# Projection work dealt to the attention batches in single contraction steps, and softmax reciprocals moved to VectorE

## The edit

- A projection unit (8 contraction steps; 1 for the norm and bias units) may now be cut after any contraction step. `spread_pair` and `spread_out` deal the steps to batches so that each batch has the same modelled time. A norm or bias unit has a batch between it and the unit whose result it reads.
- Sums of exponentials are grouped inside a block (`SUMS`), each group two batches behind its scores and always at the end of a batch; a single last step of a block makes a group of its own. The number of groups per pair stays 36.
- ScalarE no longer does `Ln` and `Exp(-x)` on the sums; VectorE does two `reciprocal` instructions of 64x512, one batch after it has added up the sums, and scales the block one batch after that.
- In the stage ahead of the loop the units go round four banks (`pf0`, `pf1`, `av`, `sm`) and not two; their order changes there.

```diff
--- before.py
+++ after.py
@@ -116,14 +116,6 @@
     return STEP[k][2] == LEN[STEP[k][1]] - 1
 
 
-def opens(k):
-    return is_first(k) or (STEP[k][2] == 1)
-
-
-def closes(k):
-    return is_last(k) or is_last(k + 1)
-
-
 def block_of(k):
     return NJ * STEP[k][0] + STEP[k][1]
 
@@ -140,51 +132,149 @@
 
 
 
-def pair_pieces(p, v_units):
+SUMS = [[] for _ in range(NBATCH + 2)]
+SUM_GROUP, _groups = {}, 0
+for _k in range(NSTEP):
+    if is_first(_k):
+        _ks = list(range(_k, _k + LEN[STEP[_k][1]]))
+        for _i in range(0, len(_ks), 2):
+            _group = _ks[_i:_i + 2]
+            SUM_GROUP.update({_s: _groups for _s in _group})
+            SUMS[_group[-1] // 2 + 2].append(_group)
+            _groups += 1
+
+
+def parts(unit):
+    return 1 if unit[0] in ("n", "b") else EC
+
+
+def time_of(unit):
+    return 0.109 if unit[0] == "v" else 0.216
+
+
+def pair_units(p):
 
     kq = [("k", p, g) for g in range(8)] + [("q", p, g) for g in range(NJ)]
-    v_units = list(v_units)
-    out, owed = [], None
+    out = []
     for i, u in enumerate(kq):
-        out += [[(u, 0)], [(u, 1)]]
-        if owed:
-            out[-1].append((owed, None))
-        owed = ("n", p, i // 4) if i % 4 == 3 else None
-        if v_units:
-            out.append([(v_units.pop(0), None)])
-            if owed:
-                out[-1].append((owed, None))
-                owed = None
-    if owed:
-        out.append([(owed, None)])
-    out.append([(u, None) for u in v_units[:1]] + [(("b", p, 0), None)])
-    out += [[(u, None)] for u in v_units[1:]]
-    return out
-
-
-
-STRIPS = True
-MORE = [3, 5, 11, 20, 22, 30]
-LESS = [0, 7, 13, 17, 25, 29, 31, 33]
-FIRST = pair_pieces(0, [("v", 0, c) for c in range(NT)])
+        out.append(u)
+        if i % 4 == 3:
+            out.append(("n", p, i // 4))
+    return out + [("b", p, 0)]
+
+
+def base_time(b):
+    return 1.16 + 0.216 * len(SUMS[b])
+
+
+def spread_pair(p, v_units):
+
+    batches = range(PB * p, PB * (p + 1))
+    queue, v_units = pair_units(p + 1), list(v_units)
+    n_kq, n_v = len(queue), len(v_units)
+    todo = sum(parts(u) * time_of(u) for u in queue + v_units)
+    after, open_unit = batches[0], None
+    for b in batches:
+        left = sum(base_time(x) for x in batches if x >= b)
+        room = (left + todo) / (batches[-1] - b + 1) - base_time(b)
+        if not n_v:
+            room = max(room, todo / max(1, batches[-4] - b))
+        last, ended = b == batches[-1], False
+        while queue or v_units or open_unit:
+            if open_unit is None:
+                head = queue[0] if queue else None
+                small = head is not None and head[0] in ("n", "b")
+                if small and (b >= after or last):
+                    FILL[b].append((queue.pop(0), 0, 1))
+                    todo -= 0.216
+                    after = b + 1
+                    room -= 0.216
+                    if ended and not last:
+                        break
+                    continue
+                behind = head is not None and not small and \
+                    1.0 - len(queue) / n_kq <= 1.12 * (1.0 - len(v_units) / max(1, n_v)) + 0.04
+                if head is not None and not small and (behind or not v_units):
+                    open_unit = [queue.pop(0), 0]
+                elif v_units:
+                    open_unit = [v_units.pop(0), 0]
+                else:
+                    break
+            u, lo = open_unit
+            n = parts(u) - lo if last else min(parts(u) - lo, max(0, round(room / time_of(u))))
+            if n == 0:
+                break
+            FILL[b].append((u, lo, lo + n))
+            room -= n * time_of(u)
+            todo -= n * time_of(u)
+            open_unit[1] += n
+            if open_unit[1] == parts(u):
+                if u[0] in ("k", "q"):
+                    after = b + 1
+                open_unit, ended = None, True
+    assert not queue and not v_units and open_unit is None
+
+
+def spread_out(units, batches, starts):
+
+    units, open_unit = list(units), None
+    todo = sum(parts(u) * time_of(u) for u in units)
+    for b in batches:
+        left = sum(base_time(x) for x in batches if x >= b)
+        room = (left + todo) / (batches[-1] - b + 1) - base_time(b)
+        last = b == batches[-1]
+        while units or open_unit:
+            if open_unit is None:
+                if b < starts[units[0][1]]:
+                    break
+                open_unit = [units.pop(0), 0]
+            u, lo = open_unit
+            n = parts(u) - lo if last else min(parts(u) - lo, max(0, round(room / time_of(u))))
+            if n == 0:
+                break
+            FILL[b].append((u, lo, lo + n))
+            room -= n * time_of(u)
+            todo -= n * time_of(u)
+            open_unit[1] += n
+            if open_unit[1] == parts(u):
+                open_unit = None
+    assert not units and open_unit is None
+
+
+FIRST = []
+_v = [("v", 0, c) for c in range(NT)]
+for _u in pair_units(0):
+    if _u[0] in ("n", "b"):
+        FIRST += [_v.pop(0), _v.pop(0)]
+    FIRST.append(_u)
+    if _u[0] in ("k", "q"):
+        FIRST.append(_v.pop(0))
+FIRST += _v
+FIRST = [(_u, 0, parts(_u)) for _u in FIRST]
+
 FILL = [[] for _ in range(NBATCH)]
 for _p in range(NP - 1):
-    _v = [("v", _p // 2 + 1, c) for c in range(16 * (_p % 2), 16 * (_p % 2) + 16)] if _p < 6 else []
-    _pieces = pair_pieces(_p + 1, _v)
-    _slots = sorted(list(range(PB)) + MORE) if _v else [b for b in range(PB) if b not in LESS]
-    for _b, _piece in zip(_slots, _pieces, strict=True):
-        FILL[PB * _p + _b] += _piece
-for _q, _at in ((0, 8), (1, 16), (2, 26)):
-    for _e in range(EC if _q < 2 else EC - 3):
-        FILL[PB * (NP - 1) + _at + _e].append((("o", _q, _e), None))
-LATE = [(("o", 2, _e), None) for _e in range(EC - 3, EC)]
-END = [(("o", 3, _e), None) for _e in range(EC)]
+    spread_pair(_p, [("v", _p // 2 + 1, c) for c in range(16 * (_p % 2), 16 * (_p % 2) + 16)]
+                if _p < 6 else [])
+STRIPS = True
+END_B = PB * (NP - 1)
+spread_out([("o", q, e) for q in range(3) for e in range(EC)][:3 * EC - 3],
+           range(END_B + 7, NBATCH), [END_B + 7, END_B + 13, END_B + 24])
+LATE = [(("o", 2, _e), 0, EC) for _e in range(EC - 3, EC)]
+END = [(("o", 3, _e), 0, EC) for _e in range(EC)]
 
 UNIT = {}
-for _piece in FIRST + FILL + [LATE, END]:
-    for _u, _half in _piece:
-        if _half in (None, 1):
-            UNIT[_u] = len(UNIT)
+for _u, _lo, _hi in FIRST + [x for f in FILL for x in f] + LATE + END:
+    if _hi == parts(_u):
+        UNIT[_u] = len(UNIT)
+N_FIRST = len(FIRST)
+BANK, BEFORE, _last = [], [], {}
+for _n in range(len(UNIT)):
+    _bank = _n % 4 if _n < N_FIRST else _n % 2
+    BANK.append(_bank)
+    BEFORE.append(_last.get(_bank))
+    _last[_bank] = _n
+
 
 def kq_ready(p):
     return 1 + max(UNIT[("k", p, 7)], UNIT[("q", p, NJ - 1)])
@@ -316,6 +406,7 @@
         gate = [sc[0][:, 0:512], sc[1][:, 0:512], av[:]]
         up = [sc[0][:, 512:1024], sc[1][:, 512:1024], sm[:]]
         turned = [pf[i][:].bitcast(BF16) for i in range(2)]
+        bank = [pf[0], pf[1], av, sm]
 
...
@@ -488,35 +578,35 @@
                                            start=(hc == 0), stop=(hc == HC - 1))
                     mm.then_inc(down_done, 1)
 
-                def fill(unit, half, strips):
+                def fill(unit, lo, hi, strips):
                     n = UNIT[unit]
-                    dst = pf[n % 2]
+                    dst = bank[BANK[n]]
                     lanes = [slice(32 * t, 32 * t + 32) for t in range(4)] if strips else [slice(0, 128)]
-                    if half in (None, 0) and n >= 2:
-                        tensor.wait_ge(fill_read, n - 1)
+                    if lo == 0 and BEFORE[n] is not None:
+                        tensor.wait_ge(fill_read, BEFORE[n] + 1)
+                    if lo == 0 and n == 2:
+                        tensor.wait_ge(g_done, 4 * EC)
                     if unit[0] in ("k", "q"):
                         _, p, g = unit
-                        if half == 0:
+                        if lo == 0:
                             if n == 0:
                                 tensor.wait_ge(turn_read, NT)
                             tensor.wait_ge(wqk_landed, 16 * (p + 1))
                         first = 0 if unit[0] == "k" else E
-                        for ec in range(4 * half, 4 * half + 4):
+                        for ec in range(lo, hi):
                             for lane in lanes:
                                 at0 = first + ec * 128
                                 mm = tensor.matmul(dst[lane, :], wqk[:, at0 + lane.start:at0 + lane.stop],
                                                    xn_group(g)[:, ec, :], start=(ec == 0), stop=(ec == EC - 1))
-                        if half == 1:
-                            mm.then_inc(fill_full, 1)
                     elif unit[0] == "v":
                         _, duo, c = unit
```

(124 more changed lines are left out.)

## The program it belongs to

```python
def _layernorm(x, axis=-1, eps=1e-5):
    ...
def _L0_attn_ref(x, Wq, Wk, Wv, Wo):          # 16 heads of 64, S = 4096, E = 1024
    pos = cosine_positional_encoding(S, DIM_HEAD)
    ...
    q = split_heads(x @ Wq) + pos[None, None]
    k = split_heads(x @ Wk) + pos[None, None]
    v = split_heads(x @ Wv)
    scores = jnp.einsum('bhqd,bhkd->bhqk', q, k) * DIM_K ** (-0.5)
    causal_mask = jnp.triu(jnp.ones((S, S), dtype=bool), k=1)
    m_inf = -jnp.finfo(scores.dtype).max
    scores = jnp.where(causal_mask[None, None], m_inf, scores)
    attn = jax.nn.softmax(scores, axis=-1)
    out = jnp.einsum('bhqk,bhkd->bhqd', attn, v)
    out = out.transpose(0, 2, 1, 3).reshape(B, S, E)
    return out @ Wo
def _L0_ffn_ref(x, w_gate, w_up, w_down):     # hidden size 3072, int weights / 127
    ...
    gate = jnp.einsum('bsd,hd->bsh', x, wg)
    up = jnp.einsum('bsd,hd->bsh', x, wu)
    h = jax.nn.silu(gate) * up
    return jnp.einsum('bsh,dh->bsd', h, wd)

x = L0_attn_x                                 # (4, 4096, 1024) f32
xn = _layernorm(x, axis=-1)
s = _L0_attn_ref(xn, Wq, Wk, Wv, Wo)
g = _silu(_L0_ffn_ref(xn, w_gate, w_up, w_down))
x = x + s * g
```

## Where the time went without the edit

| | |
|---|---|
| time before, median of 3 runs | 1418.47 us (1417.57 to 1420.9) |
| the profiled execution's own time | 1421.62 us |
| its span on the slowest core | 1420.1 us |
| TensorE matmul busy (PE) | 1271.7 us, 90% |
| ScalarE busy (ACT) | 735.7 us, 52% |
| VectorE busy (DVE) | 594.8 us, 42% |
| granted TensorE clock, the 8 cores | 0.986 to 0.990 |

### Profiler output for the unedited kernel

How to read it: one execution, slowest core, us unless ns; L and a number is a source line. 1 busy time by engine, 2 the same in 40 slices (tenths; PEclk the granted TensorE clock), 3 DMA queues, 4 the chain that set the end, 5 groups by cost and what they waited for, 6 DMA issues and landing times.

```text
span 1420.1 us, 37253 instructions; the slowest of 8 cores (1409.3 to 1420.1 us)
## 1 busy us (share of the span) xinstructions
PE 1271.7 (90%) x14677; PEld 596.6 (42%) x14677; DVE 594.8 (42%) x1211; ACT 735.7 (52%) x802; POOL 36.7 (3%) x62
## 2 busy tenths in 40 slices
PE   3899999999999999998989898889889887887797
PEld 1444444444444444643434444444444343332332
DVE  5736546453311113543443433543434434334445
ACT  1322122221111110088788787878788887887561
POOL 1000000000000000000000000000000000000000
PEclk9999999999999999999999999999999999998999
DMA  9344343342434432110100100000001000035976
GB/s 250 110 60 89 45 90 70 65 66 39 67 72 93 95 75 45 16 17 3 18 2 3 32 3 17 3 3 17 3 2 18 2 2 17 2 78 141 196 184 177
DMA packets 31303, 81.17 MB, mean 57 GB/s; under 512 B 3744, under 2 KB 3872, under 8 KB 31008
## 3 DMA queue, kind: packets, MB, share of 16 engines
q0 software_dynamic: 7520, 28.31, 13.3%
q1 hardware_dynamic: 23184, 50.37, 13.3%
q10 hardware_dynamic: 432, 0.10, 0.0%
HBM read 90.31 MB, written 16.78 MB: 75 GB/s over the span
## 4 chain that ended last, share of the span: by engine, by line
PE 70%; ACT 12%; issue 11%; DVE 4%; DMA 1%; ACTq 0%; DVEq 0%; POOL 0%; SPq 0%; POOLq 0%
PE sc L462 15%; ACT ex L678 9%; PE pf L507 9%; PE sc L486 8%; PE sc L553 7%; PE pf L516 6%; PE av L573 5%; PE pf L540 4%; PE av L462 4%; PE sm L462 4%; PE av L486 4%; PE sm L593 3%; ACT rs L668 2%; DVE den L845 1%; DMA wgu<-wgu 1%
## 5 line engine op out<-in xcount | busy, mean ns | idle before, releaser
L678 ACT ACTIVATE ex<-sc,bias 128x1024 bf16<-128x1024 f32 x544 | 576.6, 1110 | 217.3 <-PE sc L553 213.9
L553 PE MATMUL sc<-qq,kk 64*128 64x512 bf16 (+3 forms) x1280 | 190.3, 353 | 56.6 <-ACT ex L678 55.6
L462 PE MATMUL sc<-xn,wgu 128*128 128x512 bf16 x1024 | 229.1, 381 | 7.2 <-ACT xn L630 4.0
L507 PE MATMUL pf<-xn,wqk_s 128*32 128x512 bf16 (+1 forms) x2784 | 202.5, 389 | 5.2 <-DVE vv L787 3.5
L573 PE MATMUL av<-ex,vv 128*32 128x512 bf16 (+3 forms) x2560 | 177.1, 353 | 12.9 <-DVE ex L828 10.9
L462 PEld LDWEIGHTS sc<-xn,wgu 128*128 128x128 bf16 x1024 | 99.9, 98 | 126.8 <-issue 10.6
L516 PE MATMUL pf<-wv,xn 128*32 128x256 bf16 (+1 forms) x3328 | 134.3, 274 | 4.7 <-DVE vv L787 3.8
L593 PE MATMUL sm<-ex,ones_s 128*32 128x512 bf16 (+3 forms) x1280 | 115.7, 353 | 23.6 <-DVE den L847 22.4
L553 PEld LDWEIGHTS sc<-qq,kk 64*128 64x128 bf16 x1280 | 53.6, 93 | 196.3 <-issue 192.4
L647 ACT ACTIVATE tg<-sc 128x512 f32<-128x512 f32 x64 | 38.2, 597 | 162.9 <-PE sc L462 162.9
L486 PE MATMUL sc<-h,wd 128*128 128x512 bf16 x528 | 115.8, 379 | 0.0
(11 more groups left out here) (67 smaller groups left out, 892.3 us busy)
## 6 DMA issues: line engine op xcount, KB each, us to landing
wgu<-wgu POOLq DMA_DIRECT2D x24, 512.0 KB, 6.5
xo<-x_own SPq DMA_DIRECT2D x16, 512.0 KB, 16.5
xr<-x_oth SPq DMA_DIRECT2D x16, 512.0 KB, 5.7
g_spill<-ag SPq DMA_DIRECT2D x32, 256.0 KB, 3.6
gs<-g_spill SPq DMA_DIRECT2D x32, 256.0 KB, 8.8
xs<-x_t SPq DMA_DIRECT2D x32, 256.0 KB, 9.6
out_t<-os SPq DMA_DIRECT2D x32, 256.0 KB, 8.0
wd<-wd POOLq DMA_DIRECT2D x8, 768.0 KB, 8.4
```

The costliest lines, as they stand in the source:

```text
L462: mm = tensor.matmul(dst, wgu[hc % 4][:, first + ec * 128:first + (ec + 1) * 128], xn_group(q)[:, ec, :], start=(ec == 0), stop=(ec == EC ...
L507: mm = tensor.matmul(dst[lane, :], wqk[:, at0 + lane.start:at0 + lane.stop], xn_group(g)[:, ec, :], start=(ec == 0), stop=(ec == EC - 1))
L553: mm = tensor.matmul(sc[k % 2][:, hd * 512 + c0:hd * 512 + c0 + w], kk[p % 2][hd * 64:(hd + 1) * 64, slot * 128:(slot + 1) * 128], qq[p % ...
L678: scalar.activation(ex[k % 8][:], sc[k % 2][:], AF.Exp, scale=SM, bias=bias[:, NJ * p + j:NJ * p + j + 1]).then_inc(exp_done, 1)
```

## A guess before measuring

The prediction took TensorE's own list, broken by waits, as the attention loop's limit. Gains of 50 us against 32 us lost to reciprocals on VectorE left minus 18 us: 1400 us, range 1355 to 1440.

## On the chip

Run time went up by 4.4%.

The changed kernel takes 1480.2 us (median of 4 runs, 1479.2 to 1483.7) against 1418.6 us: 1.0436 times the time before, 95% interval 1.0415 to 1.0458, some 62 us slower.

The account below looks back on a forecast made before the run.

Parts of the forecast that it names:

- 3 us for a reciprocal: On VectorE in the attention loop: a guessed 3 us per reciprocal, shutting VectorE for 6 us a block, over two batches.
- 1 us a block, 32 us: TensorE held by the mask of a pair's first block and by fill banks waiting to be read, over 32 blocks.
- the mask of a pair's first block: Mask of that block's last step, said with fill banks to hold TensorE: together 1 us a block, 32 us.
- The prediction's rival: Reciprocals on VectorE at 5.5 us shut it 11 us a block; TensorE loses 96 us; about 1464 us; slower end given 0.27.
- minus 50 us: Forecast gain together from the sums' bank wait, the exponentials wait and the four banks, before the reciprocals' cost.
- The wait for the sums' bank, minus 20 us: TensorE's 22.0 us wait in the loop goes nearly whole, as VectorE has a batch to empty the bank.
- The wait for exponentials, to be halved, minus 28 us: TensorE's 51.7 us wait in the loop is halved by even batches without ScalarE's reciprocals.
- The four banks ahead of the loop, minus 2 us: In the stage ahead of the attention loop, four banks give perhaps 2 us.

## Review

### Why the prediction was wrong

The forecast was 1400 us and the time is 1480 us, outside the range, on the other side.

**The cause of the slower time is the length of the reciprocals on VectorE.** One of 64x512 takes 3.34 us, 8.0 times the 0.42 us of a copy between the same two tiles. With such copies in their place (the reciprocal left out) and all else as changed, the kernel takes 1339.4 us; with the reciprocals put back on ScalarE, 1368.3 us. So the long reciprocals cost 141 us, and what the change brings without them is 81 us against the 1420.8 us of before; both are taken from the run with copies, whose interval is 8 us to each side. Moving the reciprocals alone in the kernel before gave 1502.6 us, 82 us more, without any of the rest of the change.

**The duration was guessed well; what it would cost was not.** The prediction took 3 us for a reciprocal and measured is 3.34 us. The step that failed is the next, what such a pair of reciprocals takes from TensorE: "1 us a block, 32 us". It is 4.4 us a block, 141 us. Two things were left out.

First, the order of VectorE's list. The prediction named the mask of a pair's first block but averaged it away. Blocks of a pair have 5, 13, 21 and 29 steps; the 5-step one begins while the last block's reciprocals come due, and its last mask stands right behind both of them. TensorE's list has the product with that step at once, ahead of any fill, so no free bank helps: it stood still for 6.0 to 7.4 us there in each pair from the second to the eighth. The wait for a fill bank of kk one block later cost 3.5 to 3.6 us in five of the pairs, those for banks of vv up to 2.2 us. Summed over all rows of TensorE's waits from 600 us to the end, the changed kernel waited 140.8 us; with copies 44.3 us; before 108.6 us.

Second, the clock. TensorE's granted clock falls from 2.4 GHz to 1.2 GHz in such a wait and stays there for 4.6 us of work. I worked out the loss from stretches of 2 us, from 600 us to the end, as TensorE's busy time in each times the missing share of the clock: 52.5 us in the changed kernel, 17.2 us before, 3.3 us with copies. Between the changed kernel and the one with copies, waits (96.5 us) and clock (49.2 us) make 146 us, where the two profiled spans differ by 136.5 us (1479.1 - 1342.6): the account closes within 9 us. Against the kernel before they are 32 and 35 us; the spans differ by 59 us. About half of the loss of the change is thus clock. Filling seven of the waits with matmuls of zeros, which moved no mask and kept the clock at 1.00 where it was read, gave back 10.5 us; by the same working the loss to the clock fell from 52.5 to 39.8 us, since at the next wait the clock stayed low for longer than without the zeros.

The Trainium skill, "TensorE: Matmul & The Clock Gate", section "What's actually happening", gives these two levels and says that an idle array falls to the lower one and needs sustained work to come back. The trace agrees: 0.50 in the wait and in the 4.6 us after it, 0.89 in the next 4.1 us.

**It is the shut engine that costs, not its load.** Cut into pieces of 128 columns, at most two a batch up to the last pair, the reciprocals kept VectorE as busy (806.2 us against 801.5 us), and the kernel took 1394.8 us, faster than before.

**The divide with a repeat count of 8.** The Trainium skill, "VectorE: DVE Perf Modes", section "First, the fixed hardware budget", gives the divide a repeat count of 8. The prediction's rival took it as eight copies of 0.69 us, 5.5 us (an estimate from that page and that row); the trace has 3.34 us, and the measurement decides. Part of the gap is the wrong row: the 0.69 us is a copy out of the sums' bank, and a copy between the reciprocal's own tiles takes 0.42 us, eight of which are 3.3 us (an estimate from the same count). That agrees with the trace for this shape; whether the repeat count is the reason, no run shows. The rival priced 3 us of loss a block and came to 1464 us: too long an instruction and still too small a loss.

**The gain was too small by 31 us.** The prediction gave minus 50 us, and with copies it is minus 81 us. Term by term:

- The wait for the sums' bank, minus 20 us: the new grouping of the sums alone took 1400.3 us against 1420.7 us, so the size is right. It is luck in part. The wait of 22.4 us is all but gone, the wait for exponentials grew by 7.8 us, and the loss to the clock, by the working above, fell from 17.2 to 7.6 us.
- The wait for exponentials, to be halved, minus 28 us. The prediction gave it two parents, ScalarE's reciprocals between the exponentials and uneven batches. With copies it fell from 55.6 to 12.2 us. Even dealing with the four banks brought 32 us (1400.3 to 1368.3 us), of which some 25 us are left to the dealing; ScalarE's freedom from the reciprocals brought 29 us (1368.3 to 1339.4 us). So each parent alone was worth about the 28 us that both were given together.
- The four banks ahead of the loop, minus 2 us: they bring some 7 us. The stage from the first projection matmul to the loop's first exponential lasts 57.7 to 58.0 us in the kernel before and 50.7 us with four banks, on every core. The banks and the new order there were not tried apart.

From the kernel before to the one with copies, the waits fell by 64.3 us and the loss to the clock by 13.9 us, together 78 us, where the profiled spans differ by 77.5 us. The gain too had a part in the clock, which the prediction didn't count.

### What to carry to other kernels

An instruction's price on an engine that is far from full is not its busy time but what stands behind it in that engine's list: look there for what the limiting engine needs within its length, and measure an unknown instruction before placing it. If its price is guessed from a row, take one with the same operands: here the same copy shape took 0.69 us from one tile and 0.42 us from another. Where it must stay, cut it and deal the pieces; here that was worth 85 us at the same load. Count a wait of some microseconds of TensorE as more than itself, because the clock falls with it, and doubt a total that averages a few long waits over all blocks.

### What the runs showed of the hardware

- VectorE's reciprocal in f32: 3.34 us for 64x512, 0.889 us (median) for 64x128. The difference of 384 columns gives 6.4 ns a column, with under 0.1 us besides (an estimate from the two).
- VectorE's f32 copy of 64x512: 0.69 us out of the sums' bank (`sm` to `den`), 0.41 to 0.42 us between `den` and `rs`. The reciprocal from `den` to `rs` takes 8.0 times the latter.
- ScalarE's way, one Ln and two Exp of 64x512 at 0.62 us, is 1.9 us a block in place of 6.7 us.
- Matmuls of zeros into an open accumulation bank held TensorE's granted clock at 1.00 through a wait of some 6 us, and the 4.6 us of work after it ran at 1.00. At the next wait the clock was low for longer than without them.
